# Causal attention on one core: chunks, scores and masks as four matmuls of 32 stationary columns, operand transfers in pairs

## The chip, the core and the metric

The kernel runs on one core of one Trainium2 chip. The core has TensorE (PE in the profile, its weight loads PEld), VectorE (DVE), ScalarE (ACT), GpSimd (POOL) and SyncE (SP), each with its own queue of instructions, and 16 DMA engines that they share. The metric is the time of one execution on the device in microseconds (us). The kernel before took 1359.3 us, the median of 3 runs (1358.97 to 1361.36).

## What is computed

The reference is one block of a transformer over x of shape (4, 1024, 256), modulated by a small conditioning vector. First comes causal attention with 16 heads of 16 dimensions and rotary positions, then a second layer (an attention across the batch axis of 4 heads, a mixture of 8 experts without an activation between its two products). Only the first attention is touched by the change:

```python
h = _layernorm(x, axis=-1) * (1 + ca) + sa
q = rope(heads(h @ W_q.T + b_q))
k = rope(heads(h @ W_k.T + b_k))
v = heads(h @ W_v.T + b_v)
scores = jnp.einsum('bhtd,bhsd->bhts', q, k)
mask = jnp.where(causal, 0.0, -jnp.inf)
probs = jax.nn.softmax((scores + mask) / jnp.sqrt(jnp.float32(dh)), axis=-1)
out = jnp.einsum('bhts,bhsd->bhtd', probs, v)
x = x + ga * (out @ W_o.T + b_o)
```

## The kernel before, in words

The phase `attention` handles the four batch entries one after another. A first, separate round prepares batch 0 (and folds the two products of each expert into one matrix). Then come three looped rounds and a last one, each of them the attention of one batch entry while the next entry is prepared. Everything is unrolled, and each engine's order of work is written out by hand; semaphores tie the engines together.

The 16 heads form 4 groups g of 4 heads j. To keep fp32 accuracy in bf16 matmuls, q and k are split into three bf16 parts, and six products of parts are stacked on 96 partitions (`SROWS`); three more rows (`MROWS`) carry minus the row maximum, so that the score matmul of 99 rows gives score minus maximum. A group's `qs[g]` and `ks[g]` are put together from a scratch in DRAM by `operands(g)` on SyncE: 6 parts, for each a transfer into `qs[g]` and one into `ks[g]`, 12 transfers of 128 KB, each adding 16 to the semaphore `unit_in[g]`.

Two things are computed from them on TensorE:

- **Chunks** (`score_chunk`, L654): for the row maxima of a coming group. A chunk is 128 queries by 128 to 512 keys of one head, 48 a group. It goes to one of two banks (`bank_ps`), and DVE takes the maximum from it (L984, or L980 on the diagonal, where the causal mask is added), which frees the bank. The first chunk of a group waits until all 12 transfers of that group have landed (L650).
- **Scores for the exponential** (`scores_for_exp`): a round has 4 groups of 12 steps, a step is 128 keys by up to 512 queries, in two halves h of two heads each. On the diagonal (8 of the 12 steps) each head first gets a mask of 128 columns (L678, identity times `after16`) and then the scores added to it (L680). ScalarE takes the exponential of each half (L883) into `pt`.

`weigh_values` (L696) multiplies `pt` with the values one step later, in two column parts. It has 17 stationary columns (16 of a head, and ones for the sum), in fp32, and the four heads of the group write to partitions 32j of the same bank: four matmuls side by side, each recorded as two.

In a step PE's order is: a chunk, scores h 0, a chunk, scores h 1, a chunk, weighing part 0, a chunk, weighing part 1, a rest of chunks (`one_round`, L739 on, with `next_chunk`). `chunks_at` says which chunks stand in which step: in groups 0 to 2 those of the next groups, in the last four steps of group 2 none, and from the first step of group 3 on those of group 0 of the next batch entry. In the last round group 3 has none. The transposes (L623, L664, L707, L714), the projections of the next entry (L632, L639) and the output products (L720) are other matmuls of PE, with up to 128 stationary columns that stay as they are; they stand at given steps as well.

The next entry's q and k go from PE's projection through ScalarE (L839) to POOL, which rotates and splits them with help of DVE and ScalarE (`rotate_and_split`, L531: L511, L514, L519, L523, L528, and ScalarE's copies L844 and L848 at fixed steps). SyncE writes the parts to the scratch (L412) and reads them back as operands.

SyncE's order in a looped round is: the next x into `xb`, the operands of group 3, the gate row `ga` (L437), x again into `xg` (L443), the three rows of the maxima of groups 1 and 2 (`minus_max_rows`, L428), the parts to the scratch, the operands of group 0 of the next entry, the maxima's rows of group 3, the operands of groups 1 and 2, the maxima's rows of group 0, the result. Before each set of operands it waits for `group_done`.

Of the kernel before, what the change touches and what calls it, by code (L numbers as in the profile page):

```python
# [19 lines left out]
P = 128  # L20
# [9 lines left out]
G = H1 // J  # L30
HALF = 512
# [10 lines left out]
SROWS = len(Q_PART) * DH  # L42
MROWS = 3
# [109 lines left out]

SLOTS = 4
CHUNKS = J * 12
STEPS = 12
PT_BUFS = 3

# [18 lines left out]
PIECES = 3  # L177
PLACES = [(g, s) for g in range(G) for s in range(STEPS)] + [(G, i) for i in range(PIECES)]

# [4 lines left out]
for _n in range(TRANSPOSES, PROJECT):  # L184
    PROJECT_AT[divmod(8 + _n - TRANSPOSES, STEPS)] = (_n,)


def at(place, first, every=2):

    s, rest = divmod(place[0] * STEPS + place[1] - first, every)  # L190
    return s if rest == 0 and 0 <= s < SLOTS and place[0] < G else None


EARLY = 16
EARLY_STEP = STEPS - EARLY // 4


def chunks_at(place, last):
# [8 lines left out]
    if g == G - 1:  # L207
        return [(G, ch) for ch in range(CHUNKS * s // 10, CHUNKS * (s + 1) // 10)]
    if g == 0 and s < EARLY_STEP:
        rest, steps = CHUNKS - EARLY, EARLY_STEP - 1  # L210
        return [(1, ch) for ch in range(EARLY + rest * max(s - 1, 0) // steps, EARLY + rest * s // steps)]
# [16 lines left out]
FIRST_TURNS = {("project", n): n for n in range(PROJECT)}  # L228
FIRST_TURNS.update({(G, ch): PROJECT + ch for ch in range(CHUNKS)})
FIRST_TURNS.update({(G + 1, ch): PROJECT + CHUNKS + ch for ch in range(EARLY)})  # L230
MISC_TURNS = 16
# [18 lines left out]
def attention(nc, ins, hold):  # L250
# [4 lines left out]
    with ExitStack() as ctx:  # L255
# [7 lines left out]
        ident16, after16 = sb("ident16", [P, P], BF16), sb("after16", [P, P], BF16)  # L263
# [8 lines left out]
        part = sb("part", [P, SLOTS, 3, T], BF16)  # L272
# [3 lines left out]
        qs = [sb(f"qs{n}", [P, J, T], BF16) for n in range(G)]  # L276
        ks = [sb(f"ks{n}", [P, J, T], BF16) for n in range(G)]
# [17 lines left out]
        bank_ps = ps("bank_ps", [P, 2, HALF])  # L295
        st_ps = ps("st_ps", [P, 2, 2, HALF])
# [12 lines left out]
        bank_for_act, bank_for_dve = sem("bank_for_act"), sem("bank_for_dve")  # L309
# [6 lines left out]
        unit_in = [sem(f"unit_in{n}") for n in range(G)]  # L316
# [9 lines left out]
        SENT = 16  # L326
# [30 lines left out]
        def bank_empty(eng, r, use):  # L357

            turn = r.turns[use]
            eng.wait_ge(bank_read[turn % 2], r.bank_count(turn) + FREE)  # L360
# [7 lines left out]
        def _(sp):  # L368
# [21 lines left out]
            def folded(e):  # L390

                sp.wait_ge(fold_free, e + 1)
# [21 lines left out]
                c.wait(parts_out, 16 * SLOTS)  # L414
                sp.sem_inc(part_free, 1)

            def operands(g):
                for p in range(len(Q_PART)):
                    for w, dst, which in ((0, qs[g], Q_PART[p]), (1, ks[g], K_PART[p])):
                        src = scratch[w, which, J * DH * g:J * DH * (g + 1), :].rearrange("(j d) t -> d j t", d=DH)  # L420
                        sp.dma_start(dst[DH * p:DH * (p + 1), :, :], src).then_inc(unit_in[g], 16)
# [39 lines left out]
            r = Round(0, first=True)  # L461
# [5 lines left out]
            parts_to_scratch(r)  # L467
            sp.wait_ge(stats_read, NT)
            sp.dma_start(x_more[0], xv[:, 3, :, :]).then_inc(more_x_in[0], 16)
            operands(0)  # L470
            folded(0)
            expert_weights(4)
            folded(1)
# [1 line left out]
            folded(2)  # L475
            expert_weights(6)
            folded(3)
            operands(1)
            folded(4)
            expert_weights(7)  # L480
            folded(6)
            minus_max_rows(0)
            operands(2)
            folded(7)
            for b in range(0, B - 1):
                one_round(Round(b))
# [109 lines left out]
        def _(pe):  # L596
            pe.wait_ge(w_in, 16 * 11)
            pe.wait_ge(o_zero, 1)

            def fold(e, m, f):  # L600

                n = EXPERT_BUF[e]
                if (m, f) == (0, 0):
                    pe.wait_ge(fold_in[n], 32 * EXPERT_BUF[:e + 1].count(n))
                    if e >= 2:
                        pe.wait_ge(w12_read, e - 1)
                product = nc.tensor.matmul(w12_ps[e % 2][:, m, :], w1[n][:, f, m * P:(m + 1) * P], w2[n][:, f, :],
                                           start=(f == 0), stop=(f == FC - 1))
                column = e * KC + m
                bias = nc.tensor.matmul(o_ps[:, column:column + 1], w2[n][:, f, m * P:(m + 1) * P],  # L610
                                        b1[:, e * FC + f:e * FC + f + 1], start=(f == 0), stop=(f == FC - 1))
                if (m, f) == (KC - 1, FC - 1):
                    product.then_inc(w12_full, 1)
                    bias.then_inc(fold_free, 1)
# [29 lines left out]
            def score_chunk(r, chunk):  # L644

                g, ch = chunk[0] % G, chunk[1]
                qt, k0, keys, _ = CHUNK[ch % len(CHUNK)]
                j = ch // len(CHUNK)
                if ch == 0:
                    pe.wait_ge(unit_in[g], r.batch(UNIT, UNIT + SENT) if chunk[0] < G else r.following(UNIT, UNIT + SENT))  # L650
                    if g == G - 1:
                        pe.sem_inc(scratch_free, 1)
                bank_empty(pe, r, chunk)
                nc.tensor.matmul(bank_ps[:, r.turns[chunk] % 2, 0:keys], qs[g][0:SROWS, j, qt * P:(qt + 1) * P],  # L654
                                 ks[g][0:SROWS, j, k0:k0 + keys], start=True, stop=True).then_inc(bank_for_dve, 1)

            def misc_empty(r, *use):
                pe.wait_ge(misc_read, r.misc_count(*use) + FREE)
# [7 lines left out]
            def scores_for_exp(b, g, s, h):  # L666

                qh, kb, off, diagonal = STEP[s]
                if s == 0 and h == 0:
                    pe.wait_ge(m_in, 16 * MROWS * G * b + 16 * MROWS * (g + 1))  # L670

                pe.wait_ge(exp_done, 2 * STEPS * G * b + (2 * STEPS * g + 2 * s + h - 1 + 2 * FREE))
                if b and (g, s, h) == (0, 0, 1):
                    pe.wait_ge(tail_gated, 2 * b)
                for i in range(2):
                    j = 2 * h + i
                    if diagonal:
                        nc.tensor.matmul(st_ps[:, h, i, off:off + P], ident16[:], after16[:],  # L678
                                         start=True, stop=False, skip_group_check=True)
                    last = nc.tensor.matmul(st_ps[:, h, i, off:HALF],  # L680
                                            ks[g][0:SROWS + MROWS, j, kb * P:(kb + 1) * P],
                                            qs[g][0:SROWS + MROWS, j, qh * HALF + off:(qh + 1) * HALF],
                                            start=not diagonal, stop=True, skip_group_check=diagonal)
                last.then_inc(st_full, 1)

            def weigh_values(b, g, s, part):

                qh, kb, off, _ = STEP[s]
                pe.wait_ge(exp_done, 2 * STEPS * G * b + (2 * STEPS * g + 2 * s + 2 + 2 * FREE))
                if kb == 0 and part == 0:  # L690
# [94 lines left out]
            r = Round(0, first=True)  # L785
# [8 lines left out]

            for i in range(CHUNKS + EARLY):
                if i == CHUNKS:
                    transpose_maxima(r, 0)
# [1217 lines left out]
```

## Time and profile before

| | |
|---|---|
| median of 3 runs | 1359.3 us |
| profiled execution | 1354.74 us |
| its span, first to last instruction | 1352.9 us |
| PE busy | 1031.1 us (76%) |
| DVE busy | 786.2 us (58%) |
| ACT busy | 564.8 us (42%) |
| POOL busy | 333.9 us (25%) |
| mean granted clock of TensorE | 0.898 |

The rounds of attention with their looped and last form run from 179 to 893 us of the span. A matmul's end is modelled in the trace, so the time from one start to the next says more than its duration. A wait is idle time of an engine together with what ended it.

### The profile page before, as it was taken

The page shows a single profiled execution, that of the slowest core. Times are in us where ns is not written, and L with a number is a line of the kernel's source. Part 1 is how long each engine was busy: PE and PEld are TensorE (multiplying, and loading weights), DVE is VectorE, ACT ScalarE, POOL GpSimd, SP SyncE. Part 2 cuts the span into 40 slices and gives each one's busy share as a digit, 9 for nine tenths or more (in the row PEclk, how much of TensorE's full clock was granted, in tenths as well). Part 3 has the DMA queues.
Part 4 walks back from the last instruction along what each step waited for, and adds up shares of the span by engine and source line. Part 5 has one row for each costly group of instructions (what it writes and reads, how often), then busy time and mean ns, then how long its engine had stood idle before and what let it go on. Part 6 is the DMA issues. An engine that isn't in the chain of part 4 may idle for free. (4 is left out here: it accounts for less than half of the span.)

```text
span 1352.9 us, 20699 instructions
## 1 busy us (share of the span) xinstructions
PE 1031.1 (76%) x7856; PEld 588.6 (44%) x7856; DVE 786.2 (58%) x2238; ACT 564.8 (42%) x1017; POOL 333.9 (25%) x194
## 2 busy tenths in 40 slices
PE   2696969989889989899899899937998998703700
PEld 0386833434433434434344434424666665603600
DVE  2382745676675686665767688223576654520287
ACT  0220024455454556354564355713655555301122
POOL 1341001660104630216600110012010000058174
PEclk7798979999999999999899999977999998656955
DMA  4939791018360068150166500035013000073544
GB/s 150 321 137 258 159 137 33 1 72 121 45 128 18 1 138 99 52 94 1 59 108 71 96 21 3 2 94 169 17 32 124 18 1 1 3 156 109 172 114 125
DMA packets 95363, 117.01 MB, mean 86 GB/s; under 512 B 11727, under 2 KB 73000, under 8 KB 95137
## 3 DMA queue, kind: packets, MB, share of 16 engines
q1 hardware_dynamic: 85760, 103.32, 34.8%
q0 software_dynamic: 3072, 6.07, 1.6%
q10 hardware_dynamic: 6432, 6.30, 1.5%
q8 instruction: 62, 1.02, 0.4%
q14 instruction: 37, 0.30, 0.1%
HBM read 81.92 MB, written 35.68 MB: 87 GB/s over the span
## 5 line engine op out<-in xcount | busy, mean ns | idle before, releaser
L883 ACT ACTIVATE pt<-st_ps 128x1024 f32<-128x1024 f32 (+3 forms) x384 | 295.6, 810 | 243.8 <-PE st_ps L680 235.3
L980 DVE CUSTOM_DVE_ANT_0 junk<-bank_ps,tri 128x128 bf16<-128x128 f32 (+3 forms) x512 | 245.8, 488 | 122.5 <-PE bank_ps L654 113.8
L654 PE MATMUL bank_ps<-ks,qs 96*128 96x512 bf16 (+3 forms) x768 | 253.2, 336 | 62.8 <-DVE mp L984 31.8
L984 DVE TENSOR_REDUCE mp<-bank_ps 128x1 f32<-128x512 f32 x256 | 176.8, 691 | 85.7 <-PE bank_ps L654 78.1
L680 PE MATMUL st_ps<-qs,ks 99*128 99x512 bf16 (+3 forms) x768 | 201.2, 329 | 0.9 <-ACT pt L883 0.7
L696 PE MATMUL o_ps<-pt,vp 128*17 128x256 f32 (+3 forms) x3072 | 192.9, 337 | 0.1
L654 PEld LDWEIGHTS bank_ps<-ks,qs 96*128 96x128 bf16 x768 | 79.3, 104 | 217.8 <-DVE mp L984 65.4
L678 PE MATMUL st_ps<-after,ident 128*128 128x128 bf16 x512 | 103.5, 224 | 12.7 <-ACT pt L883 11.6
L563 POOL TENSOR_TENSOR xn<-xn,sw 128x512 f32<-128x512 f32 x16 | 20.3, 1266 | 313.8 <-DVEq L1026 313.8
L680 PEld LDWEIGHTS st_ps<-qs,ks 99*128 99x128 bf16 x768 | 74.9, 99 | 40.4 <-ACT pt L883 2.6
L696 PEld LDWEIGHTS o_ps<-pt,vp 128*17 128x17 f32 x3072 | 54.7, 96 | 81.1 <-issue 47.5
L678 PEld LDWEIGHTS st_ps<-after,ident 128*128 128x128 bf16 x512 | 50.2, 100 | 35.4 <-ACT pt L883 20.9
L632 PE MATMUL bank_ps<-ht,wqk 128*128 128x512 f32 x128 | 61.9, 615 | 2.0 <-DVE mp L984 2.0
L1277 PE MATMUL b_a_ps<-b_h_t,b_w_in 128*128 128x512 f32 x128 | 60.5, 617 | 1.6 <-ACT b_q L1397 0.9
L1485 POOL TENSOR_TENSOR b_hb<-b_h,b_bias_out 128x1024 f32<-128x1024 f32 x8 | 18.8, 2355 | 168.9 <-DVE y_all L1568 131.8
L1779 POOL DMA_INDIRECT slots_in<-y_all,e_to_i x32 | 31.5, 983 | 97.4 <-DVEq L1858 88.0
L511 POOL TENSOR_TENSOR sw<-qk,sin 128x1024 f32<-128x1024 f32 x16 | 37.7, 2356 | 69.6 <-ACT qk L839 62.7
L1872 DVE TENSOR_TENSOR e_res<-e_p_ps,held_b_sb 128x512 f32<-128x512 f32 x16 | 11.1, 692 | 72.2 <-PE e_p_ps L1716 72.2
L1421 ACT ACTIVATE b_pr<-b_s_ps,b_negm 128x128 f32<-128x128 f32 x128 | 45.3, 369 | 16.2 <-DVE b_negm L1552 16.1
L839 ACT ACTIVATE qk<-bank_ps,bqk 128x512 f32<-128x512 f32 x32 | 22.0, 687 | 71.2 <-PE bank_ps L632 71.2
L1707 PE MATMUL e_t_ps<-held_ident,e_rows 128*128 128x128 f32 x64 | 9.9, 311 | 52.6 <-DMA e_rows<-slots_in 52.6
L1792 POOL DMA_INDIRECT e_got<-slots_out,e_from_i x32 | 34.4, 1076 | 39.1 <-DVEq L1879 28.5
(217 smaller groups left out, 1708.9 us busy)
## 6 DMA issues: line engine op xcount, KB each, us to landing
qk_scratch<-part SPq DMA_DIRECT2D x16, 768.0 KB, 3.8
qs<-qk_scratch SPq DMA_DIRECT2D x96, 128.0 KB, 9.5
ks<-qk_scratch SPq DMA_DIRECT2D x96, 128.0 KB, 9.6
xn<-in_x SPq DMA_DIRECT2D x6, 1024.0 KB, 6.4
pt<-in_w_t SPq DMA_DIRECT2D x5, 1024.0 KB, 14.2
xb<-in_x SPq DMA_DIRECT2D x4, 1024.0 KB, 9.5
x<-xn SPq DMA_DIRECT2D x4, 1024.0 KB, 5.5
b_x<-x SPq DMA_DIRECT2D x32, 128.0 KB, 2.8
```

What stands on the lines that cost most here:

```text
L511: nc.gpsimd.tensor_tensor(sw[:, s % 2, :], qk[:, s, :], sin[:], ALU.mult).then_inc(t2_ready, 1)
L632: last = nc.tensor.matmul(bank, wqk[:, k, s * P:(s + 1) * P], ht[:, k, half * HALF:(half + 1) * HALF], start=(k == 0), stop=(k == KC - 1))
L654: nc.tensor.matmul(bank_ps[:, r.turns[chunk] % 2, 0:keys], qs[g][0:SROWS, j, qt * P:(qt + 1) * P], ks[g][0:SROWS, j, k0:k0 + keys], start= ...
L678: nc.tensor.matmul(st_ps[:, h, i, off:off + P], ident16[:], after16[:], start=True, stop=False, skip_group_check=True)
L680: last = nc.tensor.matmul(st_ps[:, h, i, off:HALF], ks[g][0:SROWS + MROWS, j, kb * P:(kb + 1) * P], qs[g][0:SROWS + MROWS, j, qh * HALF + ...
L696: last = nc.tensor.matmul(o_ps[32 * j:32 * j + DH + 1, lo:hi], vp[:, kb, J * g + j, :], pt[:, s % PT_BUFS, j, lo:hi], start=(kb == 0 and p ...
L883: nc.scalar.activation(pt[:, s % PT_BUFS, 2 * h:2 * h + 2, off:HALF], st_ps[:, h, :, off:HALF], ACT.Exp, scale=DH ** -0.5).then_inc(exp_do ...
L980: ins = nc.vector.tensor_tensor_reduce(out=junk[:, turn % 2, 0:keys], in0=bank_ps[:, turn % 2, 0:keys], in1=tri[:, HALF - keys:HALF], scal ...
L984: ins = nc.vector.tensor_reduce(mp[:, row, 1:2], bank_ps[:, turn % 2, 0:keys], AX.X, ALU.max)
L1277: last = nc.tensor.matmul(a_ps[:, m, :], w_in[:, k, first:first + P], h_t[:, k, :], start=(k == 0), stop=(k == KC - 1))
L1421: nc.scalar.activation(pr[k % 3][:, a, :], s_ps[:, a // 2, (a % 2) * P:(a % 2 + 1) * P], ACT.Exp, bias=negm[k % 2][:, a:a + 1], accum_out= ...
L1792: nc.gpsimd.indirect_dma_start(out=got[:, t, :], out_offset=None, in_=slots_out, in_offset=bass.IndirectOffsetOnAxis(ap=frm_i[:, t:t + 1], ...
```

## The change

Chunks (outside the first round), masks and scores are issued as four matmuls of 32 stationary columns each, to 32 partitions of the output each, by a new function `in_columns`. The semaphore is raised by the last of the four. SyncE's transfers of a group's operands go out in pairs: before each pair (one transfer into `qs`, one into `ks`) SyncE waits until all earlier ones of that group have landed. The three sets of operands of the first round are sent as before.

```diff
+COLUMNS = 32
...
-            def operands(g):
+            pairs_sent = [0] * G
+
+            def operands(g, in_pairs=True):
                 for p in range(len(Q_PART)):
+                    if in_pairs:
+                        sp.wait_ge(unit_in[g], SENT + pairs_sent[g] * 2 * 16)
+                    pairs_sent[g] += 1
                     for w, dst, which in ((0, qs[g], Q_PART[p]), (1, ks[g], K_PART[p])):
                         src = scratch[w, which, J * DH * g:J * DH * (g + 1), :].rearrange("(j d) t -> d j t", d=DH)
                         sp.dma_start(dst[DH * p:DH * (p + 1), :, :], src).then_inc(unit_in[g], 16)
...
-            operands(0)
+            operands(0, in_pairs=False)
...
+            def in_columns(out, lhs_t, rhs, start, stop):
+
+                for i in range(P // COLUMNS):
+                    part = slice(COLUMNS * i, COLUMNS * (i + 1))
+                    last = nc.tensor.matmul(out[part], lhs_t[:, part], rhs, start=start, stop=stop, skip_group_check=True)
+                return last
...
-                nc.tensor.matmul(bank_ps[:, r.turns[chunk] % 2, 0:keys], qs[g][0:SROWS, j, qt * P:(qt + 1) * P],
-                                 ks[g][0:SROWS, j, k0:k0 + keys], start=True, stop=True).then_inc(bank_for_dve, 1)
+                bank, queries = bank_ps[:, r.turns[chunk] % 2, 0:keys], qs[g][0:SROWS, j, qt * P:(qt + 1) * P]
+                if r.first:
+                    last = nc.tensor.matmul(bank, queries, ks[g][0:SROWS, j, k0:k0 + keys], start=True, stop=True)
+                else:
+                    last = in_columns(bank, queries, ks[g][0:SROWS, j, k0:k0 + keys], True, True)
+                last.then_inc(bank_for_dve, 1)
...
                     if diagonal:
-                        nc.tensor.matmul(st_ps[:, h, i, off:off + P], ident16[:], after16[:],
-                                         start=True, stop=False, skip_group_check=True)
-                    last = nc.tensor.matmul(st_ps[:, h, i, off:HALF],
-                                            ks[g][0:SROWS + MROWS, j, kb * P:(kb + 1) * P],
-                                            qs[g][0:SROWS + MROWS, j, qh * HALF + off:(qh + 1) * HALF],
-                                            start=not diagonal, stop=True, skip_group_check=diagonal)
+                        in_columns(st_ps[:, h, i, off:off + P], ident16[:], after16[:], True, False)
+                    last = in_columns(st_ps[:, h, i, off:HALF], ks[g][0:SROWS + MROWS, j, kb * P:(kb + 1) * P],
+                                      qs[g][0:SROWS + MROWS, j, qh * HALF + off:(qh + 1) * HALF], not diagonal, True)
```

## Rows read from the trace of the kernel before

**Rows 1.** Windows: width, busy time and instructions per engine, granted clock, DMA share, GB/s.
```profile
380.90:428.70 47.80, 43.89 (x359) 18.49 (x360) 30.98 (x97) 24.34 (x34) 5.27 (x3) 1.00 0.53 102
428.70:488.40 59.70, 51.28 (x400) 23.88 (x400) 42.11 (x111) 32.40 (x42) 42.66 (x19) 0.97 0.11 40
488.40:513.84 25.44, 24.70 (x283) 10.96 (x282) 15.89 (x52) 16.12 (x23) 2.14 (x1) 1.00 0.61 98
513.84:569.40 55.56, 47.73 (x411) 24.18 (x406) 39.05 (x124) 23.11 (x32) 6.90 (x5) 1.00 0.51 60
757.70:893.50 135.80, 126.08 (x1299) 59.40 (x1300) 80.20 (x252) 78.54 (x108) 9.00 (x6) 1.00 0.17 30
```
**Rows 2.** Timeline of PE in group 3 of the second round: start, duration, line, operands.
```profile
531.00 0.39 PE L654 MATMUL bank_ps<-ks,qs 96*128 96x512 bf16 x1
531.32 0.63 PE L696 MATMUL o_ps<-pt,vp 128*17 128x256 f32 x8
531.88 0.39 PE L654 MATMUL bank_ps<-ks,qs 96*128 96x512 bf16 x1
532.11 0.60 PE L680 MATMUL st_ps<-qs,ks 99*128 99x512 bf16 x2
```
**Rows 3.** Waits of PEld in the second round: total us, times, longest.
```profile
PEld bank_ps L654 <- DVE mp L984: 18.4, 29, 3.7
PEld bank_ps L654 <- issue: 17.0, 47, 0.6
```
**Rows 4.** Timeline of PE ahead of group 3 of the second round.
```profile
511.49 0.84 PE L696 MATMUL o_ps<-pt,vp 128*17 128x192 f32 x16
512.27 0.23 PE L678 MATMUL st_ps<-after,ident 128*128 128x128 bf16 x1
...
513.49 0.42 PE L696 MATMUL o_ps<-pt,vp 128*17 128x64 f32 x16
513.84 0.23 PE L654 MATMUL bank_ps<-ks,qs 96*128 96x128 bf16 x1
```
**Rows 5.** Timeline of PEld in the first round: fp32 loads of 128 columns.
```profile
74.31 0.19 PEld L610 LDWEIGHTS o_ps<-b,pt 128*128 128x128 f32 x1
74.42 0.30 PEld L607 LDWEIGHTS st_ps<-pt 128*128 128x128 f32 x2
```
**Rows 6.** Groups by form: count, busy us, mean ns, idle before.
```profile
L678 PE MATMUL st_ps<-after,ident 128*128 128x128 bf16 x512 | 103.5, 224 | 12.7 <-ACT pt L883 11.6 <-DMA qs<-mpart 0.6 <-DVE b_sb L1103 0.4
L654 PE MATMUL bank_ps<-ks,qs 96*128 96x128 bf16 x128 | 29.0, 227 | 14.6 <-DVE mp L984 7.8 <-DMA ks<-qk_scratch 4.6 <-ACT qk L839 1.0
L680 PE MATMUL st_ps<-qs,ks 99*128 99x128 bf16 x128 | 21.7, 228 | 0.0
```
**Rows 7.** Timeline of SyncE's queue: transfers for group 0 of the next entry.
```profile
495.24 0.32 SPq L421 DMA_DIRECT2D qs<-qk_scratch  x1
495.60 0.43 SPq L421 DMA_DIRECT2D ks<-qk_scratch  x1
...
500.29 0.43 SPq L421 DMA_DIRECT2D ks<-qk_scratch  x1
510.06 1.78 SPq L428 DMA_DIRECT2D qs<-mpart  x3
```
**Rows 8.** DMA issues at 495.2 to 495.7, then at 500.2 to 500.5: KB, us to landing.
```profile
qs<-qk_scratch SPq DMA_DIRECT2D x1, 128.0 KB, 3.3
ks<-qk_scratch SPq DMA_DIRECT2D x1, 128.0 KB, 3.8
...
ks<-qk_scratch SPq DMA_DIRECT2D x1, 128.0 KB, 9.8
```
**Rows 9.** Timeline of POOL: the last split of the second round.
```profile
489.51 2.14 POOL L528 TENSOR_TENSOR part<-qk,part 128x1024 bf16<-128x1024 f32 x1 [3.91 <-ACT part L848]
```
**Rows 10.** Start of the first looped round: PE's timeline, then a window.
```profile
189.68 0.29 PE L678 MATMUL st_ps<-after,ident 128*128 128x128 bf16 x1 [8.72 <-ACT pt L883]
192.00:196.00 4.00, 4.00 (x29) 1.51 (x28) 2.04 (x5) 0.85 (x2) 0.00 (x0) 0.57 1.09 115
```

More of the change, by code:

```diff
@@ L477, in _ @@
             folded(3)
-            operands(1)
+            operands(1, in_pairs=False)
             folded(4)
@@ L482, in _ @@
             minus_max_rows(0)
-            operands(2)
+            operands(2, in_pairs=False)
             folded(7)
```

## The prediction

> **What bounds the kernel now.** I read the page first, then the windows of the attention phase, then the groups and waits inside it, and last the timelines of TensorE and of SyncE. The profiled execution took 1354.74 us round a span of 1352.9, 1.8 us of it outside the span, and the median of the runs is 1359.3. I work out a difference from the profile and add it to the median. The page shows TensorE (PE) as the busiest engine. The change touches only the attention rounds. Three looped rounds of 188.4 us each follow one another (in the second, the first scores come at about 380 us and the same place returns at 569), and a last one of 136 us ends at 893. The windows cut the second round where its work changes hands (POOL's rotation of the next batch starts at 428.7, group 3 at 513.84) [rows 1]. PE is busy for 44 of 48, 51 of 60, 25 of 25 and 48 of 56 us there, VectorE (DVE) for 31, 42, 16 and 39. So PE leads, DVE's chunk maxima come second through the two banks, and I have to find which of PE's drains lie on the path.
>
> **The drain.** PE's timeline shows it [rows 2]. A chunk of 512 keys at 531.88 is followed by a score matmul 0.23 us later; the same chunk at 531.00 is followed by the weighing matmuls (17 stationary columns, four in the array side by side) only 0.32 us later: 0.09 to 0.10 us for going over. From that weighing at 531.32 to the next chunk is 0.56 us, where two passes of 256 fp32 columns, each as long as 512 bf16 ones, need 2 x 0.213 = 0.43 at the granted clock of 1.00, 2.4 GHz [rows 1]: 0.13 us for coming back. I take 0.112 us a switch. The waits show such gaps as idle that nothing released, "issue": 47 of them ahead of a chunk in one round [rows 3].
>
> **What the change removes.** Chunks, masks and scores get 32 stationary columns and so the same form as the weighing. I counted switches in PE's order of matmuls, then again with those three lines counted as narrow. What remains stands round the transposes, projections and output products, which stay at 128. By stretch of [rows 1]: 44 to 14, 46 to 16, 33 to 6, 44 to 18, and in the last round 146 to 29.
>
> **How much of that is on the path.** Followed back from its last matmul, each wait to its releaser, the second round leaves PE mostly at chunks that wait for a maximum (29 waits on L984 alone [rows 3]). The share of switches on that chain is 28 of 44, 21 of 46, 19 of 33, 33 of 44, and 82 of 146 in the last round. As work shrinks the chain can only move to places with fewer of them, so this share is more likely too high than too low, unless the walk is wrong. Gain: 30 x 0.64 x 0.112 = 2.1 us in the first stretch, 30 x 0.46 x 0.112 = 1.5 in the second, 27 x 0.58 x 0.112 = 1.7 in the third, 26 x 0.75 x 0.112 = 2.2 in the fourth, 117 x 0.56 x 0.112 = 7.3 in the last round. If all of them counted: 3.4, 3.4, 3.0, 2.9 and 13.1. If DVE took all of it: 0.
>
> **What four matmuls cost in place of one.** Four weighing matmuls stream as one: 16 records of 192 fp32 columns, so four sets, took 512.27 - 511.49 = 0.78 us with the way back [rows 4]. Less 0.13 that is 0.163 each, one stream of 384 cycles at 2.4 GHz. Of the smallest, 64 columns, four sets took 513.84 - 513.49 = 0.35 with the way back, so about 0.056 each, which is also what a 128-column bf16 set needs; there four loads of 17 columns hid in it. So I price the stream of a set at nothing more. Two ends for the loads: nothing, or four loads of 32 columns one after another. A full fp32 load of 128 columns came 0.11 us after the one before it [rows 5], so such a set could never be under 0.11 instead of 0.056: 0.055 on 512 masks, 128 scores and some 117 chunks with 128 columns (of the 128 in the row) [rows 6], 41 us, of which 0.53 on the path, 22 us. I take nothing, since the small weighing sets are the nearest rows. After a wait the first load is seen and the last of the four starts late; I put 0.03 us on each of some 25 hand-overs a round (the difference of the two directions of the switch), 0.7 us.
>
> The Trainium skill, "TensorEngine Tiling (Array Packing)", Restrictions and Gotchas, says that column tiling excludes the fast weight load, and "TensorE: Matmul & The Clock Gate", LDWEIGHTS, puts a normal load at one column per 1.2 GHz cycle. By that, loads in series would be 27 ns each, 107 a set, the second rival below; no row before shows a bf16 load of 32 columns.
>
> **Transfers in pairs.** This is the part that costs. SyncE now sends the 12 transfers of a group in one go: the first for group 0 at 495.24, the last at 500.29 [rows 7], landed 9.8 us later [rows 8], at 510.1. All 12 must be there for the first chunk of group 0, which PE reached at 513.84 [rows 4]. Slack: 3.75 us. PE takes its work in order and had no chunk in the four steps ahead, so this is one wait that holds everything behind it. In pairs, the second transfer of a pair goes out 0.36 us after the first and lands 3.8 us after that [rows 7, 8]: 4.2 us a pair, plus 0.1 that I give SyncE to go on. 6 x 4.2 + 5 x 0.1 = 25.7 us, landed at 520.9: 7.1 us after PE wanted it before. If each landed as fast as the first (3.3 us), it would be 22.5 and 3.9 us; at 4.5 a pair, 27.5 and 8.9. The transfers' start does not stay: it hangs on POOL's last split at 489.51, which waited for ScalarE's copy (L848) [rows 9], and ScalarE makes that at a fixed step. So the start moves with PE through the first two stretches (the 3.6 us above); the third stretch's 1.7 turn into waiting. Queued behind the pairs on SyncE are the rows of group 3's maxima (sent at 510.06 [rows 7], now about 517.7): they land before the last pair. Groups 1 and 2 follow, both done near 568, needed 35 us into group 3 and in the next round. At a round's start group 3's pairs run to about 409 behind the 1 MB load; the gate row and x follow, and POOL's add of the two is done by about 421, where its rotation starts at 428.7. Those cost nothing; without that cover they would cost their difference.
>
> **The clock.** PE will stand for 7.1 + 1.7 = 9 us. It stood for 8.7 us ahead of 189.68, and from 192 to 196 the granted clock was still 0.57 on average, mostly the lower level of 1.2 GHz [rows 10]. About 4 us of work at half speed, some of it covered: 1.7 us (0 to 2.9).
>
> **Sum.** A looped round: -2.1 - 1.5 - 2.2 + 7.1 + 1.7 + 0.7 = +3.7. Three of them +11.1; the last round has no transfer for group 0, -7.3 + 0.7 = -6.6. Together +4.5: 1363.8, say 1364 us.
>
> **Rivals.** (1) Faster: the switches are worth more than the chain's share. What speaks for it: from 488.4 to 513.84 PE was busy 24.7 of 25.4 us, almost never waiting for DVE [rows 1]. With all of them counted a looped round is -3.4 - 3.4 - 2.9 + 7.1 + 1.7 + 0.7 = -0.2, the last -12.4: 1346 us; with 3.9 instead of 7.1, 1336. It decides once a round gains over 9.5 us by switches, or the lateness stays under 3.5 us. Against it: DVE and ScalarE hold over a third of the chain. (2) Loads one after another: 1364 + 22 = 1386. Against it, the small weighing sets. (3) TensorE's supply of instructions: a looped round has 512 sets, with one load and one matmul each now, four of each then; with the weighing some 2500 matmuls. The densest stretch seen is 512.27 to 513.84, 24 matmuls (a weighing one is two records) and 8 loads of their own, 49 ns an instruction with no sign of a floor [rows 4]. Lower bound of the price nothing; if 49 ns were the floor, a round of 4600 instructions would need 225 us, +45 each. This step, with masks and without chunks, would have 80 instructions instead of 32 in its 1.6 us, so already at 30 ns it would grow by 0.8 us. There are four like it in a looped round and some twelve in the last: 24 x 0.8 is +20, 1384 us, the value I take.
>
> By the Trainium skill, "TensorE: Matmul & The Clock Gate", Back-to-back issue gap, a matmul takes the sequencer about 62 ns where it is decoded in software; the 48 matmuls of that step would then take 3.0 us instead of 1.6, up to +34 us over all 24.
>
> **Chances.** The forecast 0.44 (its own range 1356 to 1375), rival 1 0.34, rival 2 0.10, rival 3 0.12. The range leaves out the lower part of rival 1 and the far tail of 3: 1338 to 1388. Within 0.2% of 1359.3 (1356.6 to 1362.0) is about what a measurement of this kernel cannot tell from no change. Rival 1 and a tip of the forecast lie below: 0.37; 0.13 within; the rest above, 0.50.
>
> **What would show it.** Right: chunks and scores straight before and after a weighing without the 0.1 us; PE waiting 7 to 10 us on the transfers ahead of group 3 in three rounds, with a lower granted clock behind; more idle before L654 released by DVE. Wrong: mask sets spaced at 0.11 us (rival 2), "issue" gaps in steps with masks (rival 3), a wait at group 3 under 4 us, or a last round shorter by over 10 us (rival 1).

## The result, and the profile after

The changed kernel takes 1381.18 us (median of 4 runs, 1378.08 to 1381.72) against 1360.33 us for the kernel before (4 runs, 1358.97 to 1363.39): ratio 1.0152, 95% interval 1.0128 to 1.0175. It is 21 us slower, where 1364 with a range of 1338 to 1388 was forecast.

The page of the changed kernel: busy time and instructions of the engines, and the two queues that bring instructions (packets, MB, share). L610 is now the line of all chunks, masks and scores, L710 that of the weighing.

```profile
PE 1015.9 (74%) x13808; PEld 623.8 (45%) x13808; DVE 787.7 (57%) x2238; ACT 566.1 (41%) x1017; POOL 334.3 (24%) x194
...
q8 instruction: 109, 1.79, 0.6%
q14 instruction: 37, 0.30, 0.1%
```

PE is busy for 15 us less and has 1.8 times the instructions. Queue q8 moves pages of 16 KB of instructions: 109 now, and 62 in every kernel here with the old matmuls (the page of experiment e5 has the row).

The windows of the second looped round at about the same cuts as [rows 1], then the last round:

```profile
389.90:439.99 50.09, 44.41 (x745) 20.84 (x740) 32.36 (x97) 25.07 (x34) 5.26 (x2) 0.93 0.40 99
439.99:502.00 62.01, 52.42 (x961) 28.47 (x957) 45.98 (x124) 34.99 (x46) 44.99 (x20) 0.97 0.12 42
502.00:529.04 27.04, 18.65 (x429) 9.83 (x430) 11.96 (x39) 13.33 (x17) 0.00 (x0) 0.94 0.35 87
529.04:588.00 58.96, 50.45 (x865) 27.44 (x865) 38.94 (x123) 23.11 (x32) 6.91 (x5) 0.91 0.27 56
785.00:916.00 131.00, 116.96 (x2647) 65.50 (x2647) 79.64 (x253) 78.75 (x108) 9.91 (x6) 1.00 0.13 32
```

In the third stretch PE was busy for 24.70 of 25.44 us; now it is for 18.65 of 27.04. The last round is shorter. The timeline of PE after the change, at a hand-over between chunks and weighing, and at a diagonal step:

```profile
555.89 0.39 PE L610 MATMUL bank_ps<-ks,qs 96*32 96x512 bf16 x4
556.11 0.60 PE L710 MATMUL o_ps<-pt,vp 128*17 128x256 f32 x8
556.54 0.23 PE L610 MATMUL bank_ps<-ks,qs 96*32 96x128 bf16 x4
...
557.47 0.23 PE L610 MATMUL st_ps<-after,ident 128*32 128x128 bf16 x4
557.53 0.39 PE L610 MATMUL st_ps<-qs,ks 99*32 99x512 bf16 x4
```

A chunk of 512 to a weighing is 0.22 us where [rows 2] had 0.32; weighing to chunk is 0.43 where it had 0.56. So the drains are gone. A mask of 128 columns, four loads of 32, takes 0.06 us (557.47 to 557.53): the loads hide in the stream.

SyncE's queue and PE in the third stretch, which answer to [rows 7] and [rows 4]. The queue:

```profile
504.46 0.32 SPq L427 DMA_DIRECT2D qs<-qk_scratch  x1
504.82 1.60 SPq L427 DMA_DIRECT2D ks<-qk_scratch  x1
508.81 0.30 SPq L427 DMA_DIRECT2D qs<-qk_scratch  x1
...
525.49 0.43 SPq L427 DMA_DIRECT2D ks<-qk_scratch  x1
```

PE's timeline (in brackets the idle time before, and its releaser):

```profile
519.53 0.23 PE L610 MATMUL st_ps<-after,ident 128*32 128x128 bf16 x4
...
520.09 1.43 PE L710 MATMUL o_ps<-pt,vp 128*17 128x128 f32 x32
529.04 0.30 PE L610 MATMUL bank_ps<-ks,qs 96*32 96x128 bf16 x4 [7.52 <-DMA ks<-qk_scratch]
530.51 0.30 PE L610 MATMUL st_ps<-after,ident 128*32 128x128 bf16 x4 [1.17 <-DMA qs<-mpart]
```

A window behind it, columns as in [rows 1]:

```profile
533.00:541.00 8.00, 7.75 (x128) 3.74 (x120) 4.73 (x14) 3.48 (x5) 0.00 (x0) 0.60 0.31 69
```

The pairs take 24.5 us instead of 14.8. PE stands 7.5 us for them, 1.2 more for the maxima's rows that stood behind them on SyncE, and then runs at a granted clock of 0.60. The eight sets of the densest step take 0.56 us (519.53 to 520.09) as they took 0.57 before (512.27 to 512.84, where the next weighing starts in the kernel before).

To place the loss, I cut each round at the same exponentials in both traces (the first exponential of a step on ScalarE). Difference to the kernel before in us; g is the group, and the block "g2, 8-11" ends with the first exponential of group 3, so it holds the wait for the transfers:

```
round    g0     g1    g2,0-7  g2,8-11  g3,0-3  g3,4-11   round
  0     -2.5   -2.3   -1.5    +10.6    +2.9    -0.9      +6.2
  1     +2.0   -2.3   -1.5     +9.3    +3.0    -0.9      +9.5
  2     +2.3   -3.6   +1.5     +6.7    +2.3    -0.9      +8.3
  last  -2.1   -2.2   -1.6     -0.4    -0.1    +0.2      -6.2
```

Together +17.9. The spans differ by 26.2 (1379.1 and 1352.9); another 3.2 lie ahead of the rounds and 5.2 behind them, in phases that the change doesn't touch. Over all the kernels below the first exponential comes at 187.3 to 192.8 us and what follows the last takes 468 to 475, with the new matmuls or the old, so these 8 us are spread between runs. The kernel before was profiled in one of its faster runs, 5.6 us under its median (1354.74 against 1360.33), the changed kernel at its median; so the spans differ by 26 us and the medians by 21.

### The profile page after: what moved, and what is told of

It is laid out like the page before. It is cut to its first block and busy times, and to the rows that moved or that the text cites. A ratio compares the mean times of both kernels' runs of the same rounds, so it can differ in the third digit from the quotient of the medians.

```text
span 1379.1 us, 32616 instructions
## 1 busy us (share of the span) xinstructions
PE 1015.9 (74%) x13808; PEld 623.8 (45%) x13808; DVE 787.7 (57%) x2238; ACT 566.1 (41%) x1017; POOL 334.3 (24%) x194
## 5 line engine op out<-in xcount | busy, mean ns | idle before, releaser
L610 PE MATMUL bank_ps<-ks,qs 96*32 96x512 bf16 (+3 forms) x2816 | 244.1, 343 | 90.9 <-DVE mp L998 41.5
L610 PE MATMUL st_ps<-qs,ks 99*32 99x512 bf16 (+3 forms) x3072 | 212.7, 337 | 1.1 <-ACT pt L897 1.1
L710 PE MATMUL o_ps<-pt,vp 128*17 128x256 f32 (+3 forms) x3072 | 188.2, 338 | 0.3
L610 PEld LDWEIGHTS bank_ps<-ks,qs 96*32 96x32 bf16 x2816 | 75.0, 97 | 229.2 <-DVE mp L998 80.9
L610 PE MATMUL st_ps<-after,ident 128*32 128x128 bf16 x2048 | 110.5, 228 | 17.9 <-ACT pt L897 12.9
L710 PEld LDWEIGHTS o_ps<-pt,vp 128*17 128x17 f32 x3072 | 81.8, 100 | 48.1 <-issue 8.6
L610 PEld LDWEIGHTS st_ps<-qs,ks 99*32 99x32 bf16 x3072 | 83.1, 100 | 40.0 <-issue 6.3
L610 PEld LDWEIGHTS st_ps<-after,ident 128*32 128x32 bf16 x2048 | 55.7, 100 | 29.7 <-ACT pt L897 19.1
L576 POOL TENSOR_TENSOR gabo<-ga,bo 128x256 f32<-128x256 f32 x4 | 2.9, 734 | 190.2 <-DMA ga<-mod_rows 190.2
```

Source lines behind the costliest of these rows:

```text
L610: last = nc.tensor.matmul(out[part], lhs_t[:, part], rhs, start=start, stop=stop, skip_group_check=True)
L710: last = nc.tensor.matmul(o_ps[32 * j:32 * j + DH + 1, lo:hi], vp[:, kb, J * g + j, :], pt[:, s % PT_BUFS, j, lo:hi], start=(kb == 0 and p ...
```

## The experiments

Theory 1, from the result: the switches give what was forecast, and the pairs of group 0 cost more than that. Experiments e1 to e4 take the change apart; each was timed beside the kernel before.

**e1, the matmuls alone.** The whole change without the waits between pairs:

```diff
-                    if in_pairs:
-                        sp.wait_ge(unit_in[g], SENT + pairs_sent[g] * 2 * 16)
```

> The whole change but the wait ahead of each pair: all 12 transfers of a group go out in one go as before. Theory (the pairs' lateness ahead of group 3 eats what the drains give): the three rounds lose the wait of 9.5, 7.7 and 5.7 us and most of the slow clock behind it, some 35 us in all, so 1381 - 35 = about 1346 us, 0.990 of before; the first chunk of group 0 waits under 4 us. Rival (four times the instructions are the cost, or their pages come late behind a full queue of transfers, which the pairs prevent): 1360 us or more, with idle of PE that no semaphore explains.

Measured: 1397.51 us (1394.82 to 1400.23), ratio 1.0277 (1.0236 to 1.0317). Without the pairs, which I held to be the cost, the kernel is slower still. Theory 1 falls as far as "pairs only cost". PE's timeline in this run, early in group 3 of the second round, while operand transfers are in the queue:

```profile
539.16 0.40 PE L708 MATMUL o_ps<-pt,vp 128*17 128x128 f32 x8
539.55 0.24 PE L608 MATMUL bank_ps<-ks,qs 96*32 96x128 bf16 x4
539.61 0.39 PE L708 MATMUL o_ps<-pt,vp 128*17 128x128 f32 x7
545.86 0.37 PE L708 MATMUL o_ps<-pt,vp 128*17 128x128 f32 x1 [5.86 <-issue]
```

PE stops between the seventh and the eighth record of one part of a weighing, where the program has no wait, for 5.86 us that nothing released. The DMA queues of the same run, first from 533.1 to 542.3 us, then from 542.3 to 546:

```profile
## 3 DMA queue, kind: packets, MB, share of 16 engines
q1 hardware_dynamic: 690, 1.14, 108.5%
...
q1 hardware_dynamic: 280, 0.45, 104.2%
q8 instruction: 1, 0.02, 3.1%
```

For 9 us the transfers fill all 16 engines and no page of instructions arrives; then one does, and PE goes on. Eight more such stops, of 1.3 to 6.5 us, stand inside runs of like matmuls of this run. All idle of PE from 190 to 925 us that nothing released (total us, times, longest):

```profile
PE o_ps L708 <- issue: 18.6, 6, 5.9
PE st_ps L608 <- issue: 16.0, 5, 4.3
PE bank_ps L608 <- issue: 10.2, 4, 6.5
```

That is 45 us. Of the fifteen stops thirteen are over 1 us, and every one of them ended 1.2 to 1.8 us after a page on q8 had landed (this one at 544.2), the page before having landed 9 to 16 us earlier. Theory 2: pages of instructions come late because they share the DMA engines with the bytes of the operand transfers. The Trainium skill, "Runtime: NRT & Kernel Launch", Instruction fetch mechanics, says that each engine fetches the next 16 KiB block while it executes the current one and that this is hidden by the rate of issue; the run disagrees by 5.86 us at this place.

**e2, the pairs alone.** The kernel before with the waits of the change in the rounds:

```diff
                 for p in range(len(Q_PART)):
+                    if in_pairs:
+                        sp.wait_ge(unit_in[g], SENT + pairs_sent[g] * 2 * 16)
+                    pairs_sent[g] += 1
```

> The kernel before with the waits ahead of pairs alone, all matmuls at 128 columns. Theory: the 12 transfers of group 0 land 24.5 us after the first is sent instead of 14.8, the slack was 3.75, so PE waits 6 us, and 2.7 more at the lower clock; three rounds: 1360 + 26 = 1386 us. Rival (the pairs cost only because the narrow kernel reaches group 3 sooner): under 1370 us.

Measured: 1393.17 us (1390.75 to 1397.21), ratio 1.0254 (1.0214 to 1.0294). By blocks, "g2, 8-11" is +7.2, +7.3 and +7.9 us, and "g3, 0-3" +3.5, +3.0 and +3.0. PE's timeline at the entry of group 3 in the second round:

```profile
531.78 0.29 PE L659 MATMUL bank_ps<-ks,qs 96*128 96x128 bf16 x1 [5.21 <-DMA ks<-qk_scratch]
533.66 0.29 PE L683 MATMUL st_ps<-after,ident 128*128 128x128 bf16 x1 [1.59 <-DMA qs<-mpart]
```

Windows there:

```profile
530.00:538.00 8.00, 4.39 (x16) 1.80 (x17) 2.09 (x9) 2.54 (x3) 0.00 (x0) 0.50 0.35 69
538.00:546.00 8.00, 8.00 (x65) 3.46 (x63) 4.92 (x15) 2.73 (x4) 0.00 (x0) 0.74 0.31 68
```

The lateness of 7.1 us of the prediction is there to 0.8, and the clock costs 3 us and more where 1.7 was put. The expectation had 6 us for the wait and 2.7 for the clock in each round; in addition, 3.9 us fell in group 0 of round 2, which e5 explains. Pairs on their own give nothing back.

**e3, half of the matmuls.** Only the chunks in 32 columns; masks and scores stay at 128, and no pairs. Against e1:

```diff
-                        in_columns(st_ps[:, h, i, off:off + P], ident16[:], after16[:], True, False)
-                    last = in_columns(st_ps[:, h, i, off:HALF], ks[g][0:SROWS + MROWS, j, kb * P:(kb + 1) * P],
...
+                        nc.tensor.matmul(st_ps[:, h, i, off:off + P], ident16[:], after16[:],
+                    last = nc.tensor.matmul(st_ps[:, h, i, off:HALF],
...
```

> Only the chunks as four matmuls of 32 columns, masks and scores at 128, no pairs. Chunk to weighing now goes without a switch, but chunk to score and back costs one each. Theory (only the number of switches counts): as many switches as before in a full step (four), so 1360 us within 5. Rival (narrow matmuls are better or worse in themselves, by their loads or their number): away from that by over 5 us.

Measured: 1381.96 us (1379.27 to 1387.01), ratio 1.0167 (1.0123 to 1.0212). The theory's 1360 is missed by 22 us; by its number the rival is met, but what the trace shows is more switches and late pages, not narrow matmuls that cost more in themselves. The rounds are +5.0, +7.0, +6.5 and +2.8 us. I count 872 switches in its trace against 651 before: chunks no longer drain against the weighing but against the scores. The 221 more at 0.11 us are 24 us; if half of it lies on the path, an estimate, that is 12 of the 21. Three stops inside runs of like matmuls (3.0, 2.3 and 3.3 us, at 79 pages) are the other 9. A part of this change is worse than none of it.

**e4, the whole change, but group 0 in one go:**

```diff
-                    operands(0)
+                    operands(0, in_pairs=False)
```

> The whole change, but the transfers of group 0 in the looped rounds without the waits; groups 1 to 3 stay in pairs. Theory: only group 0's transfers are late, so this is as fast as without any pairs, 1346 us, within 3. Rival (the other groups' pairs cost too, as through the gate row and x behind them): slower than without pairs by over 4 us. Second rival (pairs help where they are not late, by letting pages of instructions through): faster than without pairs by over 4 us.

Measured: 1347.75 us (1346.27 to 1350.22), ratio 0.9915 (0.9887 to 0.9944): faster than both kernels. The pairs cost 33 us in group 0 (1381.2 less 1347.8) and save 50 in groups 1 to 3 (1397.5 less 1347.8). PE's timeline at the entry of group 3, and ahead of it:

```profile
506.44 0.51 PE L610 MATMUL st_ps<-qs,ks 99*32 99x384 bf16 x3 [1.97 <-issue]
...
510.78 1.14 PE L710 MATMUL o_ps<-pt,vp 128*17 128x128 f32 x32
511.74 0.24 PE L610 MATMUL bank_ps<-ks,qs 96*32 96x128 bf16 x4
```

No wait at 511.74, and by the windows a granted clock of 1.00 behind it. A stop for a page remains at 506.44, while the group's 12 transfers are under way.

**e5 to e8** test theory 2. **e5, the old matmuls with e4's transfers.** Against e2:

```diff
-                    operands(0)
+                    operands(0, in_pairs=False)
```

> The kernel before, its matmuls as they were, but the operand transfers of groups 1 to 3 go out in pairs; those of group 0 in one go. Theory (pairs help only by letting pages of instructions through, and the kernel before asks for 62 pages against 109 of the changed one): there is little to help here, 1361 us within 4. Rival 1 (pairs help or hurt by themselves, by when the transfers land or by what else runs in the queue): group 1 to 3 in pairs saves here what it saved in the narrow kernel, tens of us, so under 1340, or costs over 1366.

Measured: 1367.55 us (1359.04 to 1372.44), ratio 1.0047 (1.0021 to 1.0073). The 50 us that pairs save with the new matmuls aren't there with the old ones, as theory 2 wants. But it is 6 us slower, just over the 1366 from which the rival counts, so something else does cost. The blocks put +5.3 us into group 0 of round 1 and +1.5 into that of round 2. The timelines of POOL and DVE there:

```profile
418.58 4.51 POOL L578 TENSOR_TENSOR xn<-xn,gabo 128x2048 f32<-128x2048 f32 x1 [2.33 <-DMA xn<-in_x]
...
418.75 4.42 DVE L1008 CAST mpart<-mres 32x128 bf16<-32x128 f32 x1
```

The row of instruction packets on its page:

```profile
q8 instruction: 62, 1.02, 0.3%
```

In the kernel before, the two operations lay apart:

```profile
408.42 4.54 POOL L573 TENSOR_TENSOR xn<-xn,gabo 128x2048 f32<-128x2048 f32 x1 [4.03 <-DMA xn<-in_x]
...
416.96 0.21 DVE L1003 CAST mpart<-mres 32x128 bf16<-32x128 f32 x1
```

The pairs of group 3 push `xg` back on SyncE, POOL's add of 4.5 us starts 10 us later, the cast of the maxima on DVE only 2, and so they meet: the cast then takes 4.42 us instead of 0.21. DVE ends with POOL, and the chunks wait for DVE. The same collision stands in e2 (4.10 us at 628.32) and in the changed kernel:

```profile
426.00 4.53 POOL L579 TENSOR_TENSOR xn<-xn,gabo 128x2048 f32<-128x2048 f32 x1 [2.29 <-DVE mp L998]
...
428.22 2.39 DVE L1017 CAST mpart<-mres 32x128 bf16<-32x128 f32 x1
...
624.56 4.58 DVE L1018 TENSOR_TENSOR mpart<-mres,mpart 32x128 bf16<-32x128 f32 x1
```

By the Trainium skill, "SBUF — State Buffer", SBUF: two separate sides, GpSimd and some operations of DVE share one pair of ports, held for a whole instruction by the first that takes it; the traces agree, with both engines ending within 0.1 us of each other (423.09 and 423.17 in e5).

**e6, e4 with 64 columns,** which leaves 78 pages on q8:

```diff
-COLUMNS = 32
+COLUMNS = 64
```

> The kernel that beat both (whole change, group 0 in one go, 1347.8 us) with sets of two matmuls of 64 stationary columns in place of four of 32. It has about 6,000 fewer instructions of TensorE. Theory of the drain (TensorE drains whenever the width of the stationary block changes, and weighing uses blocks of 32): the switches are back, 459 more of them at 0.11 us, of which some 230 count, 25 us, less 5 us of page stalls that go: 1368 us (1360 to 1375). Rival (only 128 against less than 128 columns drains): the drains stay away, and fewer instructions make it faster than the one in 32 columns: 1340 us (1335 to 1346).

Measured: 1382.67 us (1378.96 to 1387.82), ratio 1.0142 (1.0112 to 1.0173). The theory's side, though 15 us more than it put and outside its range. PE's timeline:

```profile
563.75 0.52 PE L710 MATMUL o_ps<-pt,vp 128*17 128x192 f32 x8
564.20 0.41 PE L610 MATMUL bank_ps<-ks,qs 96*64 96x512 bf16 x2
564.53 0.52 PE L710 MATMUL o_ps<-pt,vp 128*17 128x192 f32 x8
```

Both ways cost a drain again (0.33 for a chunk of 512, where the stream is 0.21). So it isn't narrow against wide: the blocks must be those of the weighing. There are 645 switches between these and wider blocks against 191 in e4. That isn't all of them, for going from 64 to 128 columns drains too, 0.34 us from one start to the next behind a chunk of 512:

```profile
547.40 0.41 PE L610 MATMUL bank_ps<-ks,qs 96*64 96x512 bf16 x2
547.74 0.44 PE L721 MATMUL misc_ps<-ident,o_sb 128*128 128x128 f32 x2
```

With these, which the expectation left out, it is about 575 switches more than in e4, 66 us at 0.115. The rounds are 37 us longer than e4's, and e4's stops for pages (11 us in its trace) are gone: a share on the path of 0.6 to 0.7, where I had put a half. The Trainium skill, "TensorEngine Tiling (Array Packing)", Key Properties, says that a change of the tiling mode drains TensorE, and the trace agrees.

**e7 and e8, thin transfers.** From round 1 on each operand transfer carries 128 of the 1024 tokens, with the old matmuls (e7) and with e1's (e8), no pairs in either. The rest of q and k keeps the values of an earlier round, so both give another output and serve for timing alone:

```diff
-                        sp.dma_start(dst[DH * p:DH * (p + 1), :, :], src).then_inc(unit_in[g], 16)
+                        sp.dma_start(dst[DH * p:DH * (p + 1), :, 0:keep], src[:, :, 0:keep]).then_inc(unit_in[g], 16)
```

> The kernel before, but from round 1 on each operand transfer carries only 128 of the 1024 tokens (the rest of q and k stays as it was, so the output is another one). It is the base line for the next run. Theory: the kernel before hardly waits for its transfers or for pages, 1357 us (1350 to 1361). Rival (the wide kernel, too, loses tens of us to full queues): under 1345.

> Matmuls in 32 columns as in the changed kernel, no pairs, and the thin transfers of the run before it (128 of 1024 tokens from round 1 on). Theory (pages of instructions come late because they stand behind the bytes of the operand transfers): the 37 us by which columns alone were slower turn over; no stall over 2.5 us inside a run of like matmuls, and the time is 1336 us (1325 to 1346), some 20 us below the wide kernel with thin transfers. Rival (the supply of 109 pages is short by itself, or narrow matmuls cost more whatever the queues hold): the stalls stay, over 1370 us.

Measured: e7 1360.58 us (1356.85 to 1367.16), ratio 0.9999 (0.9975 to 1.0023); e8 1333.72 us (1332.34 to 1337.17), ratio 0.9789 (0.9763 to 0.9815). Fewer bytes do nothing for the old matmuls and 64 us for the new ones (1397.5 less 1333.7). All that is left in e8 of the 45 us of idle that nothing released in e1, in the same stretch of time:

```profile
PE bank_ps L608 <- issue: 2.5, 2, 1.3
```

Theory 2 is shown: the same 109 pages are no burden where the engines aren't full of transfers. The idle shrinks by 42 us and the time by 64; where the other 20 or so lie was not followed. By blocks the rounds of e8 are -6.8, -6.4, -7.4 and -6.4 us against the kernel before, 27.0 in all. That is what the drains are worth with nothing in the way.

**e9, e10 and e12, how many at a time.** All have the whole change. e9: group 0 four at a time, the rest in pairs. e10: all groups four at a time (`p % 2 == 0` in place of `p % every == 0`). e12: group 0 six at a time, the rest in pairs (`every=3`). The edit for e9:

```diff
-                    if in_pairs:
+                    if in_pairs and p % every == 0:
...
-                    operands(0)
+                    operands(0, every=2)
```

> The whole change, but group 0's twelve transfers go out four at a time (three waits, not six); the other groups stay in pairs. Theory (a batch costs about 1.9 us of latency and 1.1 us for each transfer, worked out from twelve in 14.8 us and six pairs in 24.5 us): group 0 lands 19 us after it is sent, 5.5 us earlier than in pairs, so that TensorE stands some 2 us for it in place of 7.7; the clock may still fall. Pages of instructions come sooner than with all twelve in the queue. 1350 us (1344 to 1358). Rival (any wait in group 0 costs the clock and the whole of its lateness): 1370 us or more.

> The whole change with four transfers at a time in all groups. Theory: as the run before it, but groups 1 to 3 let pages of instructions through half as often; of the 50 us that pairs of groups 1 to 3 save, a fifth is lost: 1358 us (1350 to 1368). Rival (a page needs only one opening in the queue): the same time as the run before it, within 3 us.

> The whole change, but group 0's twelve transfers go out six at a time, so with one real wait between two batches; the other groups in pairs. A wait in the queue opens a gap of about 3 us in what lands (seen in the run with fours: 312.3 to 314.9 and 318.3 to 321.5 us). Theory (the place of group 0 has nearly no slack, and each gap costs TensorE its length or more, while the page of instructions that group 0 in one go holds up by 2.1 to 2.7 us a round comes through in the gap): lateness of one gap against one page stall in each of three rounds, so it is level with the version that sends group 0 in one go, by ratio to the kernel before 0.9915: 0.993 (0.988 to 0.998), 1351 us. Rival (the whole price of waits in group 0 is paid from the first wait on, by the clock that falls after any stand): ratio over 1.000.

Measured: e9 1365.43 us (1359.85 to 1370.68), ratio 1.0058 (1.0038 to 1.0078); e10 1370.84 us (1365.54 to 1372.23), 1.0081 (1.0054 to 1.0108); e12 1357.18 us (1351.28 to 1363.82), 0.9989 (0.9967 to 1.0010). With e4 and the changed kernel that makes a series in the number of batches of group 0: 1 batch 0.9915, 2 batches 0.9989, 3 batches 1.0058, 6 batches 1.0152. My model of a batch was too kind for e9 and e12: both fell between their theory and their rival. e10 met neither reading. The first chunk of group 3 in e9, then in e12's first round:

```profile
519.85 0.30 PE L610 MATMUL bank_ps<-ks,qs 96*32 96x128 bf16 x4 [3.29 <-DMA ks<-qk_scratch]
```

```profile
325.31 0.24 PE L610 MATMUL bank_ps<-ks,qs 96*32 96x128 bf16 x4 [2.18 <-DMA ks<-qk_scratch]
```

Already the first gap is a wait on the path, and the 3.0 us of "g3, 0-3", the clock's block, are there in e9 (+3.3, +2.4, +3.2) and in one round of e12 (+3.0, +0.5, +0.3). In e10 the looped rounds are 1 to 2 us shorter than e9's; the last is 3.8 us longer by a collision of cast and add (3.53 us at 794.62). So no loss by fewer openings in the queue shows, which is nearer to the rival's reading, that one opening is enough for a page, but the median is 5.4 us above e9's and this isn't shown.

**e11, x in quarters.** e4, and the 1 MB of `xb` in four transfers, each sent when the one before has landed:

```diff
-                    sp.dma_start(xb[:], x_next[:, bass.ds(b, 1), :, :].rearrange("p o t d -> p (o t) d")).then_inc(x_in, 16)
+                    for i in range(4):
+                        sp.wait_ge(x_in, 64 * b + 16 * (i + 1))
+                        sp.dma_start(xb[:, 2 * i:2 * i + 2, :], x_batch[:, 2 * i:2 * i + 2, :]).then_inc(x_in, 16)
```

> The version that beat both (whole change, group 0 in one go, 1347.8 us), and the next batch's 1 MB of x goes out as four transfers, each sent when the one before it has landed. Theory (the stalls of about 2 us in the steps after 4 of group 0 are pages behind that transfer): they go, 1344 us (1339 to 1348). Rival (those stalls are the group 3 transfers' doing, which are sent in the same steps, and SP's later waits delay them): 1347 to 1353 us.

Measured: 1351.58 us (1348.67 to 1353.86), ratio 0.9935 (0.9917 to 0.9954), inside the rival's range. The theory's stops did go: those of 1.9 us at 388.43 and 1.5 at 573.73 in e4 have no counterpart. What came in their place is neither theory nor rival. SyncE's queue, DVE and PE in round 1:

```profile
385.81 0.37 SPq L443 DMA_DIRECT2D xb<-in_x  x1
...
389.29 1.38 DVE L960 TENSOR_SCALAR xn<-xb,stat 128x256 f32<-128x256 f32 x4 [2.69 <-issue]
...
391.32 0.30 PE L613 MATMUL bank_ps<-ks,qs 96*32 96x128 bf16 x4 [3.74 <-DVE mp L1001]
```

The last quarter of x goes out at 385.81 and lands 3.4 us later, at 389.2, 15 us into the round; in e4 the whole of x had landed 9 us into it. DVE needs x for the next entry, stands until it is there, and takes no maxima meanwhile, so PE stands 3.7 us for a bank; in round 2 it is 4.0 us at 582.55, with the last quarter landed at 580.4 and DVE going on at 580.5. The waits between quarters made x itself late, and that the time fell into the rival's range was luck. e4 stays the best version.

## Why the prediction came out as it did

The time is inside the range, on the side that had half of the chance, 17 us above the number. That it is inside is in part luck: the forecast's own mechanism had 1356 to 1375, and the range went on to 1388 for rival 2, which is false, and rival 3, which was right only in that some supply of instructions is short. Point by point:

- **Switches, right.** Forecast from the drain of 0.112 us, the counts (651 to 192 over all; the traces agree) and the share on the chain: 6.8 us a looped round (2.1 + 1.5 + 1.7 + 2.2 less 0.7) and 6.6 in the last, 27.0. e8 measured 27.0. The parts are off: group 3 gave 1.2 where 2.2 less its hand-overs stood, the first stretches more. That the totals agree to a tenth is luck. Rival 1, all switches counting, is false: e8 would have been some 20 us faster still.
- **Four matmuls in place of one, right.** Nothing for the streams; rival 2 (loads one after another, 0.11 us a set) is false by the 0.06 us between masks and scores.
- **Group 0's transfers, right in mechanism and nearly in size.** 25.7 us forecast and 24.5 measured; the lateness of 7.1 was 7.2 to 7.9 in e2. In the changed kernel, with the third stretch's gain turned to waiting, the block from step 8 to group 3 lies 10.3, 9.6 and 7.9 us above e8's, 27.8 against 26.4 forecast (three times 7.1 + 1.7). The rows of group 3's maxima, said to land before the last pair, cost a wait of 1.2 us behind it.
- **The clock, mis-sized.** 1.7 us a round was put; the four steps behind the wait lost 3.2, 3.3 and 2.6 against e8, 9.1 in place of 5.1. The term came from 4 us at 0.57 [rows 10], but the window from 533 to 541, two and more steps into the group, is still at 0.60: the low level lasts longer than those rows let see.
- **"Those cost nothing", wrong.** This is the step that failed: the pairs of group 3 at a round's start. The time of POOL's add was foreseen. "Done by about 421" is 40.9 us after the first exponential of the round before the change (380.1); it ended 41.0 us after that of the changed kernel (430.5 against 389.5), ahead of POOL's rotation at 440.0. But it was compared with this wrong neighbour, POOL's own rotation, and not with DVE's cast, which it holds up. 3.7 us in the changed kernel (0.8 in round 1 and 2.9 in round 2, by steps against e8).
- **Supply of instructions, looked for in the wrong place.** Rival 3 had a shortage of instructions and a time of 1384 near the result, but as a rate of TensorE's sequencer, from the densest steps. Those steps run at full rate (0.56 us for the eight sets from 519.53). The shortage is one of pages behind full DMA queues. In the changed kernel it costs little (a stop of 2.0 us at 400.91 in round 1, one of 1.2 us at 696.04 in round 2, in steps that are 2.1 and 3.0 us longer than e8's), because the pairs let pages through. The prediction took the pairs of groups 1 to 3 as neither cost nor gain; they are what keeps 50 us away. The forecast left out both the cost of late pages and the gain of the pairs against it, and in the changed kernel the two nearly cancel: that too is luck.

The sum: forecast -27.0 + 26.4 + 5.1 = +4.5. Measured in the rounds +17.9: -27.0 for drains (e8), +27.8 lateness, +9.1 clock, and 8 us of the rest, 3.7 of it collisions and about 5 the steps with stops for pages, less small differences the other way. Of the 13.4 between them the clock is 4.0, the lateness 1.4, the rest 8.

## What to carry to other kernels

An edit that multiplies instructions also multiplies the pages that must come through the same DMA engines as the data: look for idle "issue" inside runs of like matmuls, and whether the instruction queue moved anything while the transfers filled the engines. Letting gaps into a queue buys these pages, but only where the transfer has slack; where the next consumer needs the last byte, send it in one go (e4 against the changed kernel: 33 us from one argument; in e11 the quarters of x came late in the same way). And before a step off the path is called free, compare its new time with everything that shares a port with its engine, not only with its own next job.

## What the runs showed of the hardware that I had not expected

- PE stood 5.9 us, and once 6.5, inside a run of like matmuls. Ahead of the first, transfers filled the 16 DMA engines (108.5% by the packets' times) and no page of 16 KB came for 9 us. With the old matmuls and their 62 pages (before, e2, e5, e7), none of this shows.
- A DVE cast of 32 x 128 elements took 4.42 us instead of 0.21 beside a POOL add.
- Blocks of 64 columns next to blocks of 17 at positions of 32 drain TensorE by about 0.12 us, as much as 128 columns do, and blocks of 64 next to blocks of 128 do too.
- What stays open: why a first gap of some 3 us in group 0's transfers costs nearly 10 us by the medians of e12 against e4, where the spans of the two profiled runs are 4 us apart (1349.9 and 1345.9); its runs spread over 12 us, and I can't say which waits make the longer ones.
